# Ranks after the picks and new layouts in the sort, and fetches that wait for the third one back

## The edit

In the sort, the ranks of a chunk are made after its picks. The one-hot `lowT` is stored row by row (`x j`) instead of column by column (`j x`), so VectorE reads the low parts in order and TensorE takes its weights at a stride of 60 elements. The comparison of keys goes no longer in place as int16 but as float32 into `lowT`'s memory, turned to `j x`, from where the sum over it reads in order. The loads of low parts, features and keys become three separate ones, each behind a wait of its own. In `fetch`, every 7th transfer first waits until the third one back has landed; each piece of 14 has three semaphores in turn for that.

```diff
@@ -743,7 +743,7 @@
                 parts_i = sb("sort_parts_i", [P, 2, L], I32, c)
                 low = sb("sort_low", [P, L, P], BF16, c)
                 high = sb("sort_high", [P, L, HT], BF16, c)
-                lowT = sb("sort_lowT", [P, L, P], F32, c)
+                lowT = sb("sort_lowT", [P, P, L], F32, c)
                 keys = sb("sort_keys", [P, P * L], I16, c)
                 lows = sb("sort_lows", [P, P * L], U8, c)
                 side_bank = ps("sort_side", [P, 512], c=c)
...
@@ -769,12 +769,15 @@
                         for s in range(2):
                             k = 2 * i + s
 
+                            sp.wait_ge(ones_ready, k + 1)
+                            sp.sem_inc(loading, 1)
+                            sp.dma_start(lows[:].unsqueeze(1), every_low[:, bass.ds(k, 1), :]).then_inc(lows_loaded, 16)
+                            sp.wait_ge(rows_ready, k + 1)
+                            sp.sem_inc(loading, 1)
+                            sp.dma_start(feat[s][:], attr.rearrange("(p j) f -> p j f", p=P)[:, bass.ds(k * L, L), :]).then_inc(loaded[s], 16)
                             sp.wait_ge(ranked, k + 1)
+                            sp.sem_inc(loading, 1)
                             sp.dma_start(keys[:].unsqueeze(1), earlier_keys[:, bass.ds(k, 1), :]).then_inc(keys_loaded, 16)
-                            sp.dma_start(lows[:].unsqueeze(1), every_low[:, bass.ds(k, 1), :]).then_inc(keys_loaded, 16)
-
-                            sp.wait_ge(rows_ready, k + 1)
-                            sp.dma_start(feat[s][:], attr.rearrange("(p j) f -> p j f", p=P)[:, bass.ds(k * L, L), :]).then_inc(loaded[s], 16)
 
                 @block.gpsimd
                 def _(pool):
...
@@ -824,16 +827,19 @@
                         v.tensor_tensor(low[:], iota(P), part(0, P), ALU.is_equal)
                         v.tensor_tensor(high[:], iota(HT), part(1, HT), ALU.is_equal)
 
-                        dve.wait_ge(keys_loaded, 32 * k + 32)
-                        v.tensor_tensor(lowT[:], lows[:].rearrange("p (x j) -> p j x", j=L),
-                                        own_near.unsqueeze(2).to_broadcast([P, L, P]), ALU.is_equal).then_inc(ones_ready, 1)
+                        dve.wait_ge(lows_loaded, 16 * k + 16)
+                        v.tensor_tensor(lowT[:], lows[:].rearrange("p (x j) -> p x j", j=L),
+                                        own_near.unsqueeze(2).to_broadcast([P, P, L]), ALU.is_equal).then_inc(ones_ready, 1)
 
                     def rank_in_tile(k):
 
+                        dve.wait_ge(keys_loaded, 16 * k + 16)
                         by_row = keys[:].rearrange("p (x j) -> p x j", j=L)
-                        v.tensor_tensor(by_row, by_row, parts[:, 2, :].unsqueeze(1).to_broadcast([P, P, L]), ALU.is_equal).then_inc(matched, 1)
+                        match = lowT[:].rearrange("p x j -> p (x j)")
+                        v.tensor_tensor(match.rearrange("p (j x) -> p x j", j=L), by_row,
+                                        parts[:, 2, :].unsqueeze(1).to_broadcast([P, P, L]), ALU.is_equal).then_inc(matched, 1)
                         dve.wait_ge(matched, k + 1)
-                        v.tensor_reduce(rank[:], keys[:].rearrange("p (x j) -> p j x", j=L), AX, ALU.add).then_inc(ranked, 1)
+                        v.tensor_reduce(rank[:], match.rearrange("p (j x) -> p j x", j=L), AX, ALU.add).then_inc(ranked, 1)
 
                     def weigh(t, n):
 
...
@@ -862,6 +868,7 @@
                         v.tensor_tensor(base[:, w, :], base[:, w - 1, :], streams[:, w - 1, :], ALU.add).then_inc(based, 1)
                     dve.wait_ge(based, WAYS + 1)
                     v.tensor_copy(own_near, own_part[:]).then_inc(ranked, 1)
+                    dve.sem_inc(ones_ready, 1)
                     for n in range(2):
                         dve.sem_inc(placed, 1)
                     for n in range(3):
...
@@ -870,13 +877,13 @@
                         for s in range(2):
                             k = 2 * i + s
                             one_hots(k)
-                            rank_in_tile(k)
                             for g in range(STEPS):
                                 t, n = k * STEPS + g, s * STEPS + g
                                 weigh(t, n)
                                 if g >= 1:
                                     pick(t - 1, n - 1, s)
                             pick(k * STEPS + (STEPS - 1), s * STEPS + STEPS - 1, s)
+                            rank_in_tile(k)
                             hand_on(k, s)
 
                 @block.scalar
...
@@ -931,14 +938,14 @@
 
                         pe.wait_ge(picked, t + 1)
                         for w in range(WAYS):
-                            last = mm(pG[n % 3][:, w * HT:(w + 1) * HT], lowT[:, WAYS * g + w, :], cnt[n % 2][:, w * HT:(w + 1) * HT],
+                            last = mm(pG[n % 3][:, w * HT:(w + 1) * HT], lowT[:, :, WAYS * g + w], cnt[n % 2][:, w * HT:(w + 1) * HT],
                                       start=True, stop=True, skip_group_check=True)
                         last.then_inc(summed, 1)
 
                     with pe.Fori(0, NCH // 2) as i:
                         for s in range(2):
                             k = 2 * i + s
-                            pe.wait_ge(ones_ready, k + 1)
+                            pe.wait_ge(ones_ready, k + 2)
                             for g in range(STEPS):
                                 t, n = k * STEPS + g, s * STEPS + g
                                 update(t, g)
...
@@ -947,24 +954,34 @@
 
 
 
-        fetched = [[semaphore(f"fetched{way}_{n}") for n in range(NPC)] for way in range(2)]
+        FLIGHT = 3
+        fetched = [[[semaphore(f"fetched{way}_{n}_{q}") for q in range(FLIGHT)] for n in range(NPC)] for way in range(2)]
+        in_class = [len(range(q, TP, FLIGHT)) for q in range(FLIGHT)]
 
         EARLY = 2 * TP
 
-        def fetch(pool, rows, end, V, way, tiles_of=range(HT)):
+        def fetch(pool, rows, end, V, way, nth, tiles_of=range(HT)):
 
             for h in tiles_of:
+                n, at = h // TP, h % TP
+                if at == TG:
+                    pool.wait_ge(fetched[way][n][at % FLIGHT], 16 * in_class[at % FLIGHT] * (nth - 1) + 16 * (at // FLIGHT))
+                if at == 0 and n > 0:
+                    pool.wait_ge(fetched[way][n - 1][TP % FLIGHT], 16 * in_class[TP % FLIGHT] * nth)
                 pool.indirect_dma_start(out=V[:, h, :], out_offset=None, in_=rows,
-                                        in_offset=bass.IndirectOffsetOnAxis(ap=end[:, h:h + 1], axis=0)).then_inc(fetched[way][h // TP], 16)
+                                        in_offset=bass.IndirectOffsetOnAxis(ap=end[:, h:h + 1], axis=0)
+                                        ).then_inc(fetched[way][n][at % FLIGHT], 16)
 
         def await_group(engine, g, way, nth):
 
-            engine.wait_ge(fetched[way][g * TG // TP], 16 * TP * nth)
+            for q in range(FLIGHT):
+                engine.wait_ge(fetched[way][g * TG // TP][q], 16 * in_class[q] * nth)
 
         def await_fetch(engine, way, nth):
 
             for piece in fetched[way]:
-                engine.wait_ge(piece, 16 * TP * nth)
+                for q in range(FLIGHT):
+                    engine.wait_ge(piece[q], 16 * in_class[q] * nth)
 
         class Carry:
 
...
```

More of the change, by code:

```diff
@@ L416, in _ @@
                         pool.wait_ge(pstate_ready, NC + 1)
-                        fetch(pool, scan_pool, end_src, H, 1, range(EARLY))
+                        fetch(pool, scan_pool, end_src, H, 1, 1, range(EARLY))
                 @block.vector
@@ L755, in scatter_by_source @@
                 scattered = [semaphore(f"scattered{s}") for s in range(2)]
-                (rows_ready, rows_used, split, parted, keys_loaded, matched, ranked, ones_ready, based, snapped, updated, summed,
+                (rows_ready, rows_used, split, parted, loading, keys_loaded, lows_loaded, matched, ranked, ones_ready, based, snapped, updated, summed,
                  picked, placed, place_ready, issuing) = (
-                    sem(n) for n in ("rows_ready", "rows_used", "split", "parted", "keys_loaded", "matched", "ranked", "ones_ready",
+                    sem(n) for n in ("rows_ready", "rows_used", "split", "parted", "loading", "keys_loaded", "lows_loaded", "matched", "ranked", "ones_ready",
                                      "based", "snapped", "updated", "summed", "picked", "placed", "place_ready", "issuing"))
@@ L1173, in _ @@
                                    allow_small_or_imprecise_dtypes=True).then_inc(s_iota, 1)
-                    fetch(pool, scan_pool, end_src, VP, 1, range(EARLY, HT))
-                    fetch(pool, scan_wsum, end_dst, V, 0)
+                    fetch(pool, scan_pool, end_src, VP, 1, 1, range(EARLY, HT))
+                    fetch(pool, scan_wsum, end_dst, V, 0, 1)
                     await_fetch(pool, 1, 1)
@@ L1398, in _ @@
```

(4 more changed lines are left out.)

## What the kernel has to compute

```python
def reference(x, src, dst, edge_attr_32, edge_type_8, edge_weight1, ...):
    h = relu(layernorm(x))
    x = x + segment_sum(h[src] * edge_weight1, dst) @ W.T + b            # layer 0
    seg_sum, seg_max = segment_sum(attr, src), segment_max(attr, src)    # layer 1: by src
    x = x + mlp(concat(seg_sum, seg_max, seg_mean, u))
    msg = hw[etype, src] / deg[dst]                                      # layer 2
    x = x + update(segment_sum(msg, dst))
    e = leaky_relu(el[src] + er[dst]); a = softmax over segments of dst  # layer 3
    return x + elu(segment_sum(z[src] * a, dst))
```

## The kernel as it stood

| | |
|---|---|
| time, median of 3 runs | 17297.08 us (17295.23 to 17299.17) |
| the profiled execution's own time | 17296.74 us |
| span of its trace | 17295.0 us |
| GpSimd (POOL) busy | 12853.7 us, 74% |
| VectorE (DVE) busy | 8578.1 us, 50% |
| ScalarE (ACT) busy | 2764.4 us, 16% |
| TensorE (PE) busy | 2113.8 us, 12% |

### Its profile

How to read it: one execution, slowest core, us unless ns; L and a number is a source line. 1 busy time by engine, 2 the same in 40 slices (tenths; PEclk the granted TensorE clock), 3 DMA queues, 4 the chain that set the end, 5 groups by cost and what they waited for, 6 DMA issues and landing times. The chain is left out here.

```text
span 17295.0 us, 69907 instructions
## 1 busy us (share of the span) xinstructions
PE 2113.8 (12%) x17889; PEld 1963.8 (11%) x17889; DVE 8578.1 (50%) x7106; ACT 2764.4 (16%) x1894; POOL 12853.7 (74%) x13469
## 2 busy tenths in 40 slices
PE   1222322222222011011500000000010000000001
PEld 1112322222222010011400000000010000000001
DVE  6778988888887677777511111111141222222223
ACT  0001111111111223222311111111110111111111
POOL 6777777777777677777667777777777777777776
PEclk9998656666666555555755555555555555555555
DMA  4212121121111333333322221222132222222222
GB/s 82 54 49 72 68 68 59 68 68 59 68 66 51 99 106 115 111 113 108 109 62 53 53 52 50 53 54 53 49 47 44 50 55 55 55 52 53 55 55 49
DMA packets 613753, 1142.94 MB, mean 66 GB/s; under 512 B 331104, under 2 KB 383041, under 8 KB 571201
## 3 DMA queue, kind: packets, MB, share of 16 engines
q0 software_dynamic: 430432, 388.76, 12.0%
q10 hardware_dynamic: 34560, 436.30, 6.3%
q1 hardware_dynamic: 148704, 317.25, 5.7%
HBM read 617.82 MB, written 523.59 MB: 66 GB/s over the span
## 5 line engine op out<-in xcount | busy, mean ns | idle before, releaser
L403 POOL DMA_INDIRECT rel_G<-rel_table,rel_idx x3240 | 3068.6, 947 | 1086.8 <-issue 987.1
L787 POOL DMA_INDIRECT by_src<-H,sort_place_i x3240 | 3137.8, 968 | 987.4 <-issue 984.4
L403 POOL DMA_INDIRECT att_G<-att_table,att_idx x3240 | 3057.0, 944 | 992.6 <-issue 992.6
L403 POOL DMA_INDIRECT lead_rows<-h_table,wsum_idx x3120 | 2963.4, 950 | 1020.0 <-issue 949.9
L562 DVE SCALAR_TENSOR_TENSOR rel_Gf<-rel_Sf,rel_keep_first,rel_Gf 128x64 f32<-128x64 f32 x54 | 18.1, 335 | 3548.9 <-ACT rel_Gf L659 3548.9
L538 DVE TENSOR_TENSOR_SCAN att_near<-att_near,er_in 128x60 f32<-128x60 f32 x54 | 19.1, 354 | 3008.7 <-DMA att_G<-att_table,att_idx 3008.7
L934 PE MATMUL pG<-sort_cnt,sort_lowT 128*128 128x98 f32 x6480 | 1129.2, 330 | 109.5 <-DVE sort_prod L843 109.5
L934 PEld LDWEIGHTS pG<-sort_cnt,sort_lowT 128*128 128x128 f32 x6480 | 1021.9, 240 | 110.9 <-DVE sort_prod L843 110.9
L706 PE MATMUL wsum_C<-wsum_high,wsum_low 128*128 128x98 fp8e4 x6480 | 563.6, 282 | 3431.2 <-DVE wsum_high L440 3431.2
L706 PEld LDWEIGHTS wsum_C<-wsum_high,wsum_low 128*128 128x128 fp8e4 x6480 | 522.8, 142 | 3472.1 <-issue 3472.1
L439 DVE TENSOR_TENSOR wsum_low<-iota_b,wsum_parts 128x3840 fp8e4<-128x3840 bf16 x216 | 895.9, 4148 | 13.1 <-DVE wsum_parts L431 13.1
(11 more groups left out here) (389 smaller groups left out, 7406.8 us busy)
## 6 DMA issues: line engine op xcount, KB each, us to landing
scan_att<-att_S ACTq DMA_DIRECT2D x54, 1980.0 KB, 6.6
scan_wsum<-wsum_S ACTq DMA_DIRECT2D x54, 1920.0 KB, 6.4
sort_keys<-key_rows SPq DMA_DIRECT2D x54, 1920.0 KB
scan_pool<-pool_S ACTq DMA_DIRECT2D x72, 1440.0 KB, 5.1
scan_rel<-rel_S ACTq DMA_DIRECT2D x54, 1920.0 KB, 6.4
pool_row<-by_src SPq DMA_DIRECT2D x36, 1485.0 KB, 6.1
sort_lows<-low_rows SPq DMA_DIRECT2D x54, 960.0 KB
sort_feat<-in_attr SPq DMA_DIRECT2D x54, 960.0 KB
```

The lines of the kernel that those rows point to most:

```text
L403: pool.indirect_dma_start(out=G[s][:, j, :], out_offset=None, in_=table, in_offset=bass.IndirectOffsetOnAxis(ap=idx[s][:, j:j + 1], axis=0 ...
L787: pool.indirect_dma_start(out=by_src, out_offset=bass.IndirectOffsetOnAxis(ap=place_i[s][:, j:j + 1], axis=0), in_=row[s][:, j, :], in_off ...
```

## Expected

The prediction took GpSimd's issuing of indirect transfers as the bound everywhere the change acts. Its terms, 0 for the sort and +1 to +8 us for the fetches, gave 17,299 us, range 17,283 to 17,325.

## On the chip

The kernel now needs 0.83% more time.

The kernel became slower: 17439.51 us (median of 8, 17433.23 to 17449.13) against 17295.85 us (8 runs of before beside it, 17294.2 to 17302.87), a ratio of 1.0083 with a 95% interval of 1.0072 to 1.0094, some 144 us. The profiled execution took 17462.78 us. It lies 23 us above the median of its kernel, and GpSimd's transfers last 947 ns (median) in its other layers too, where they lasted 944 before; so its span difference of 166 us is not all the change's.

The account below looks back on a forecast made before the run.

Parts of the forecast that it names:

- GpSimd bounds the sort as long as VectorE's chunk is under 76.4 us: Sort: GpSimd's scatter issue, 76.4 us a chunk, sets the time; only a VectorE loss beyond the slack lengthens it.
- VectorE's chunk is 75.2 us, with 1.2 us of slack: Sort: VectorE's chunk, read between two starts of the high one-hots, takes 75.2 us, 1.2 us quicker than GpSimd.
- The in-order reads save 11.4 us a chunk: Sort, VectorE: one-hots and ranking sum fall from 13.1 and 14.55 us to 8.1 us each, saving 11.4 us.
- The strided write of the comparison gives back up to 8 us: Sort, VectorE: the compare now writes at a stride and may cost up to 8 us a chunk.
- The lost overlap costs 3 to 5 us: Sort: ranking after the picks no longer overlaps the first table look-ups, costing some 3 to 5 us (estimate).
- TensorE's weight loads stay as they are, and VectorE stays below 76.4 us: Sort: the sum held no term for TensorE's loads; VectorE stays below 76.4 us, so the stage keeps its length.
- a rival of doubled loads: Sort, TensorE: strided weight loads double from 1021.9 us, adding 18.9 us a chunk; about 17,630 us; slower had 0.08.
- The waits of the fetches cost 1 to 8 us: Fetches: 13 waits in 98, in each of four sets, mostly find the transfer landed; +1 to +8 us.

## Afterwards

### Why the prediction was wrong

**What happened.** In the sort, GpSimd issues 60 scatters a chunk in 76.4 us and used to set the pace alone. The change made VectorE's chunk longer than that: its places come every 78.9 us on average ((5774.9 - 1594.3) / 53 chunks, by the starts of the last and the first instruction that hands places on), so GpSimd waits 2.6 us in 52 chunks, 136.7 us in all. Part of that takes the place of issue time, so from the first scatter to the last it is 131.8 us more (4255.8 for 4124.0 us). The first scatter starts 7.7 us later (1595.4 for 1587.7 us), so the last one starts 139.5 us later, and the measured medians differ by 143.7 us. The other 4 us are not pinned down.

**The main cause is two parts of the change together, and neither is enough alone.** Storing the one-hot row by row makes TensorE load its float32 weights at a stride of 240 bytes: 324 for 192 ns in the median, a step of look-up and pick 2.05 us for 1.14. Making the ranks behind the picks takes away the 22.7 us of VectorE's work under which the first three look-ups used to run, so that all 15 steps stand open on VectorE's chain. With the weights in order again and the ranks still behind the picks the kernel took 17299.23 us, and with the ranks ahead again and the weights still strided 17298.86 us, both beside 17293.56 us for the kernel before, no difference outside the interval (0.9992 to 1.0013 times the time before). Both kept the three separate loads and the waits of the fetches, so neither of these is the cause. The strided weights put alone into the kernel before gave 17298.36 us, at the same 324 ns a load.

The free pace of VectorE, the length of its chunk over the first four, in which GpSimd doesn't hold it back, shows the sum of it against GpSimd's 76.4 us. The time before is 17295.85 us beside the changed kernel and 17293.56 us beside the others.

| weights (VectorE's one-hot) | ranks | compare and sum | free pace, us | time, us |
|---|---|---|---|---|
| in order (13.1 us) | ahead | 8.1 + 14.55 us | 69.7 | 17295.85 |
| in order (13.1 us) | behind | 13.0 + 8.15 us | 71.1 | 17299.23 |
| strided (8.15 us) | ahead | 8.1 + 14.55 us | 74.5 | 17298.36 and 17298.86 |
| strided (8.15 us) | behind | 13.0 + 8.15 us | 78.2 | 17439.51 |
| strided (8.15 us) | behind | 8.1 + 14.55 us | 80.6 | 17525.38 |

**Point by point.**
- *GpSimd bounds the sort as long as VectorE's chunk is under 76.4 us.* Right; all the kernels measured fit it. With free paces from 69.7 to 74.5 us they lie within 6 us of the time before. Above it, the mean pace over the whole sort counts: (78.9 - 76.4) x 53 is 132 us for the changed kernel, which lost 143.7, and (80.7 - 76.4) x 53 is 228 us for the same kernel with comparison and sum put back to their old layouts, which lost 231.8 (17525.38 us); in both the first scatter also starts 7 to 8 us later.
- *VectorE's chunk is 75.2 us, with 1.2 us of slack.* A misreading of one pair of starts in the middle of the sort. There VectorE's chain was itself held back by GpSimd, through ScalarE's wait for the rows (1194.0 us in 49 waits). Its free pace was 69.7 us and the slack 6.7 us. Nor did "stays below 76.4" follow from 75.2: with its own upper bounds the prediction came to 75.2 - 11.4 + 8 + 5 = 76.8 us.
- *The in-order reads save 11.4 us a chunk.* Right to 0.1 us: 13.1 to 8.15 us and 14.55 to 8.15 us.
- *The strided write of the comparison gives back up to 8 us.* It gave back 4.9 (8.14 to 13.0 us).
- *The lost overlap costs 3 to 5 us.* With weights in order it cost 2.9 (worked out from two kernels that also differ in the form of the comparison): the free pace rose by 71.1 - 69.7 = 1.4 us although comparison and sum together had become 1.5 us cheaper. With strided weights it was 6.1, since a look-up that no longer hides is then a longer one.
- *TensorE's weight loads stay as they are, and VectorE stays below 76.4 us.* This step failed. The loads grew from 1021.9 to 1556.0 us, by half, and VectorE's chunk came to 78.9 us. Between the changed kernel and the same with weights in order, the free pace differs by 7.0 us (78.16 for 71.14) although the one-hot is 4.96 us cheaper in the changed one: the strided loads cost 12.0 us a chunk. With the ranks still ahead of the picks they cost 9.8 (74.5 - 69.7 + 4.96), which alone would have stayed under the bound. The prediction had put this term at nothing in its sum and kept it for a rival of doubled loads, with 0.08 for slower. That rival's mechanism was the right one. Its 18.9 us was too large, and it was added to a wrong 75.2 without the strided write and the lost overlap, which gave 82.7 us a chunk and 17,630 us. In the terms measured the chunk is 69.7 - 11.4 + 4.9 + 2.9 + 12.0 = 78.1 us; this sum closes by construction, as its last two terms were worked out from the paces themselves.
- *The waits of the fetches cost 1 to 8 us.* The trace has 14.9 us of them in 10 waits, above the 8, but in the time nothing of them is told from zero: of two kernels with strided weights and the ranks ahead, the one with these waits (17298.86 us) and the one without (17298.36 us) are alike.

**Why order matters to a reader.** "Advanced Engine Details and Errata" of the Trainium skill, section "SBUF Cachelines", says that SBUF is kept in lines of 16 bytes and that reading from a different line each time costs extra. At 240 bytes between float32 weights every read is on another line, and in order four share one. The trace agrees in direction, by 324 for 192 ns a load, and so do VectorE's two reads that became contiguous, 13.1 to 8.15 us and 14.55 to 8.15 us (the second went from int16 to float32 as well). No run here took another stride, so the length of the lines themselves is not shown.

### What to carry to other kernels

A layout has a reader on each engine: before turning a tile to suit the engine that writes it, price the other engine's reads of it, even where that engine is idle most of the time, because its latency may be a link in the busy one's chain. Slack under a bounding engine is read where the other engine runs free (here the first chunks), never where it may already be waiting for the bounding one. And when two parts of a change each eat into the same slack, add them up before asking whether either matters: below the bound each was free within the noise, and above it every microsecond a chunk counted some 54 times.

### What the runs showed of the hardware

The price of the stride depends on TensorE's clock. Busy time, granted clock (PEclk) and DMA of two stretches of one chunk, for the look-ups alone, before and then after:

```profile
3016.40:3022.60 6.20, 5.78 (x24) 5.35 (x24) 0.53 0.06 14
3049.40:3060.90 11.50, 11.31 (x83) 9.96 (x82) 1.00 0.15 48
```

```profile
3035.20:3043.50 8.30, 7.76 (x31) 7.34 (x31) 0.55 0.70 250
3044.00:3064.00 20.00, 19.81 (x80) 18.70 (x79) 1.00 0.06 14
```

The eight loads of one step in the first stretch of each, before and then after:

```profile
3016.44 1.82 PEld L934 LDWEIGHTS pG<-sort_cnt,sort_lowT 128*128 128x128 f32 x8
```

```profile
3035.29 1.93 PEld L941 LDWEIGHTS pG<-sort_cnt,sort_lowT 128*128 128x128 f32 x8
```

In the first stretch of each, after 31 and 46 us without work on TensorE, the granted clock is about half, the lower level of 1.2 GHz, and the eight loads of a step take 1.82 us in order and 1.93 at a stride, 6% more. At the full 2.4 GHz they take 0.97 and 1.90 us. The strided load hardly gets faster with the clock, so the stride takes away just what the higher clock gives. The busy DMA of the third row (0.70) is not the reason: with the stride put alone into the kernel before, the eight loads at the lower level take 1.93 us too, at a DMA share of 0.07.

VectorE's passes of 7680 elements took 8.15 us wherever reads and writes were in order, whether of bfloat16, int16, uint8 or float32. They took 13.1 us with uint8 read at 60 bytes, 14.55 us with int16 read at 120 bytes, and 13.0 us with float32 written at 512 bytes.
